# Second-pass messages multiplied out of PSUM, and the round for wide tiles in the middle of the convolutions, in a graph network kernel

**Profile.** The page is one execution under the profiler, slowest core; times in us unless marked ns, Lnnn a source line. Parts: engine busy times, 40 slices in busy tenths (PEclk is TensorE's granted clock), DMA queues, the critical chain, the costliest instruction groups (busy, mean ns, idle before and its releaser), DMA issues.

```text
span 3783.6 us, 65145 instructions
## 1 busy us (share of the span) xinstructions
PE 2571.5 (68%) x15050; PEld 1747.5 (46%) x15051; DVE 1862.7 (49%) x4062; ACT 1421.2 (38%) x2631; POOL 2559.8 (68%) x2545
## 2 busy tenths in 40 slices
PE   1788888868888885888888889952221124556348
PEld 1466666645555554544444444431111113555248
DVE  7555555555555566533333333333332334666448
ACT  3333333230000002422222222229877777777600
POOL 4577777467777760677777777746777777777730
PEclk9898998969999897999999999985555556877669
DMA  4233333335555551798889888877655556777358
GB/s 116 66 102 102 102 102 99 101 117 175 168 176 172 169 185 65 237 307 289 287 281 296 284 288 291 283 243 274 218 184 200 202 184 226 265 267 254 111 174 265
DMA packets 339095, 749.99 MB, mean 198 GB/s; under 512 B 66424, under 2 KB 130268, under 8 KB 333856
## 3 DMA queue, kind: packets, MB, share of 16 engines
q1 hardware_dynamic: 242656, 497.83, 38.0%
q0 software_dynamic: 93440, 218.82, 19.4%
q10 hardware_dynamic: 2880, 32.11, 2.2%
HBM read 465.29 MB, written 283.22 MB: 198 GB/s over the span
## 4 chain that ended last, share of the span: by engine, by line
POOL 35%; PE 33%; issue 14%; DVE 7%; DMA 6%; DVEq 3%; ACT 3%; SPq 0%; POOLq 0%; ACTq 0%
POOL m_tab L824 18%; PE PS L1562 9%; POOL arena L792 8%; POOL H L792 8%; PE PS L1572 8%; PE PS L1755 3%; DMA m_tab<-Q,pos_i 3%; PE PS L1635 2%; PE PS L1558 2%; DMA Q<-base_tab 1%; PE PS L1734 1%; PE PS L1739 1%; PE PS L1617 1%; DVEq L1149 1%; PE PS L1725 1%
## 5 line engine op out<-in xcount | busy, mean ns | idle before, releaser
L792 POOL DMA_INDIRECT Q<-h_tab,src_i x960 | 954.4, 994 | 398.1 <-issue 272.9
L824 POOL DMA_INDIRECT m_tab<-Q,pos_i x784 | 837.9, 1069 | 275.0 <-issue 232.3
L1764 PE MATMUL PS<-ident,arena 128*128 128x128 f32 x784 | 195.9, 398 | 695.6 <-DVE arena L1462 611.6
L792 POOL DMA_INDIRECT H<-p_tab,src_i x400 | 383.2, 958 | 235.6 <-issue 119.4
L1572 PE MATMUL PS<-Q 128*128 x2684 | 420.2, 302 | 147.1 <-DVE arena L1141 67.9
L997 ACT ACTIVATE arena<-PS,LB 128x512 f32<-128x512 f32 x392 | 247.8, 683 | 719.9 <-PE PS L1739 717.1
L1764 PEld LDWEIGHTS PS<-ident,arena 128*128 128x128 f32 x784 | 128.8, 200 | 755.9 <-issue 532.5
L1572 PEld LDWEIGHTS PS<-Q 128*128 128x128 f32 x2684 | 355.6, 205 | 230.5 <-issue 226.7
L792 POOL DMA_INDIRECT arena<-p_tab,src_i x384 | 365.1, 951 | 117.0 <-issue 115.5
L1739 PE MATMUL PS<-arena,WC 128*128 128x512 f32 x784 | 369.9, 594 | 0.0
L1734 PE MATMUL PS<-H,Q 128*128 x1464 | 355.3, 385 | 0.0
(11 more groups left out here) (232 smaller groups left out, 4356.6 us busy)
## 6 DMA issues: line engine op xcount, KB each, us to landing
z_tab<-arena SPq DMA_DIRECT2D x196, 512.0 KB
Q<-z_tab SPq DMA_DIRECT2D x196, 512.0 KB, 6.3
Q<-m_tab SPq DMA_DIRECT2D x234, 264.0 KB, 3.9
arena<-in_edge_t SPq DMA_DIRECT2D x196, 256.0 KB, 3.5
m_tab<-arena SPq DMA_DIRECT2D x48, 792.0 KB
m_tab<-src_i SPq DMA_DIRECT2D x112, 264.0 KB
arena<-dst_tab SPq DMA_DIRECT2D x196, 128.0 KB, 4.4
count_tab<-Q SPq DMA_DIRECT2D x11, 1568.0 KB
```

The lines of the kernel that those rows point to most:

```text
L792: nc.gpsimd.indirect_dma_start(row(s, k), None, table, bass.IndirectOffsetOnAxis(src_i[:, t:t + 1], 0)).then_inc(landed[s], 16)
L824: nc.gpsimd.indirect_dma_start(m_tab, bass.IndirectOffsetOnAxis(pos_i[:, t:t + 1], 0), mrow[:, s, k, :], None).then_inc(ms.scattered[s], 16)
L1764: ins = turn(PS[:, 2 + q, t * P:(t + 1) * P], msg_t[:, q, t * P:(t + 1) * P], ident[:])
```

**Timings so far.**

- median of 3 runs: 3792.48 us (3784.37 to 3803.76)
- profiled execution: 3785.41 us, its span 3783.6 us
- busy share of the span: PE 68%, DVE 49%, ACT 38%, POOL 68%
- chain that ended last: POOL 35%, PE 33%, issue 14%, DVE 7%, DMA 6%
- convolution 1, 2: about 60 to 740 us, 780 to 1440 us
- pass 1, pass 2: about 1555 to 2520 us, 2540 to 3641 us
- ACT, one pass over 128 x 512 in 2600 to 3200 us: sigmoid and abs 803 ns, exp and ln 617 ns, row copy out of PSUM 574 ns
- DVE, same stretch: scaling 540 ns, max-and-add 684 ns, multiply 681 ns

**Task.**

```python
def _sage_conv(x, src, dst, W_nbr, W_root, b):
    msgs = x[src]
    summed = jax.ops.segment_sum(msgs, dst, num_segments=N)
    deg = jax.ops.segment_sum(jnp.ones((src.shape[0], 1), x.dtype), dst, num_segments=N)
    agg = summed / jnp.maximum(deg, 1.0)
    return agg @ W_nbr + x @ W_root + b

h = jnp.maximum(_layernorm(x, axis=-1), 0.0)
h1 = jax.nn.relu(_sage_conv(h, src, dst, W1_nbr, W1_root, b1))
x = x + _sage_conv(h1, src, dst, W2_nbr, W2_root, b2)
h = jnp.maximum(_layernorm(x, axis=-1), 0.0)
z = jnp.concatenate([h[src], h[dst], edge_attr_128], axis=1) @ W.T + b
mean = jnp.mean(z, axis=0)
var = jnp.mean(jnp.square(z - mean), axis=0)
z = (z - mean) * jax.lax.rsqrt(var + 1e-5) * gamma + beta
msg = jax.nn.sigmoid(z[:, :128]) * jax.nn.softplus(z[:, 128:])
out = x + h + zeros.at[src].add(msg)
```

**Change tried.** In pass 2, VectorE's scaling and ScalarE's copies of the rows are gone. ScalarE computes gate, absolute value, ReLU, exp and ln. TensorE transposes the gate into one PSUM bank and the ReLU into another, on which it then adds the transposed logarithm by a float32 product with the identity (relu + ln(1 + exp(-abs)) is the softplus). VectorE copies the gate rows out of PSUM and multiplies them with the other bank straight into the rows to be scattered; it also copies the column of source indices. In VectorE's order the one-hots and sums of sorted rows stand ahead of the message. In the convolutions the round for wide tiles stands behind the ninth iteration instead of the first, and the waits and the loads of counts around it follow.

```diff
--- before.py
+++ after.py
@@ -45,7 +45,7 @@
     RZ = 8
     DITER = NG // RZ
     MR = 10
-    LAG, AHEAD = 10, 4
+    LAG = 10
     PER = 2 * MR
     MID = 15
     MIDS = FIRST // PER
@@ -67,6 +67,8 @@
     CD = [2, 4]
     CITER = ITEMS + 1
     PAIRS = (CITER - 2) // 2
+    HALFWAY = PAIRS // 2
+    SO_FAR = 2 * HALFWAY + 1
     BUILT = [0, 3, 6, 9, 12, 14, IT]
     FINAL = [0, 10, 20, 30, 40, NT, NT]
     MID_SORTS, MID_ROOTS, END_SORTS, END_ROOTS = 10, 5, 4, 2
@@ -273,7 +275,7 @@
         shot, a = carve(q_space, a, SD, GE)
         MSUM, a = carve(arena, 0, NT, F)
         soft, a = carve(arena, a, RZ, GE)
-        msg_t, a = carve(arena, a, 2, GE)
+        gate_rows, a = carve(arena, a, 2, GE)
         outs, _ = carve(q_space, 0, NI, NB * F)
         h_space = H[:].rearrange("p a b -> p (a b)")
         gate, a = carve(h_space, 0, RZ, GE)
@@ -386,9 +388,9 @@
         norm.var, norm.root = sem("norm_var"), sem("norm_root")
         norm.ready = sem("norm_ready")
         ms = Sems()
-        ms.z_in, ms.act_step, ms.dve_step = ring("msg_z_in", RZ), sem("msg_act_step"), sem("msg_dve_step")
-        ms.abs_ready, ms.ln_ready, ms.soft_ready = sem("msg_abs_ready"), sem("msg_ln_ready"), sem("msg_soft_ready")
-        ms.msg_t_ready, ms.turned = sem("msg_t_ready"), sem("msg_turned")
+        ms.z_in, ms.act_step, ms.relu_ready = ring("msg_z_in", RZ), sem("msg_act_step"), sem("msg_relu_ready")
+        ms.abs_ready, ms.ln_ready = sem("msg_abs_ready"), sem("msg_ln_ready")
+        ms.gate_taken, ms.turned = sem("msg_gate_taken"), sem("msg_turned")
         ms.row_ready, ms.scattered, ms.pads_zeroed = (
             sem("msg_row_ready"), ring("msg_scattered", RZ), sem("msg_pads_zeroed"))
         sg = Sems()
@@ -486,15 +488,17 @@
 
             for s in range(CS):
                 slot(0, s, 0)
-            extra()
-            if written_out:
-                for b in range(PAIRS):
-                    for s in range(2 * CS):
-                        slot(1, s, b)
-            else:
-                with eng.Fori(0, PAIRS) as b:
-                    for s in range(2 * CS):
-                        slot(1, s, b)
+            for b0, b1 in ((0, HALFWAY), (HALFWAY, PAIRS)):
+                if written_out:
+                    for b in range(b0, b1):
+                        for s in range(2 * CS):
+                            slot(1, s, b)
+                else:
+                    with eng.Fori(b0, b1) as b:
+                        for s in range(2 * CS):
+                            slot(1, s, b)
+                if b0 == 0:
+                    extra()
             for s in range(CS):
                 slot(2, s, 0)
 
@@ -727,7 +731,7 @@
                 at = back8(d, s, 0)
                 if at:
                     g = group_of(*at)
-                    sp.wait_ge(ms.dve_step, g + 1)
+                    sp.wait_ge(ms.relu_ready, g + 1)
                     sp.wait_ge(ms.abs_ready, g + 1)
                     sp.dma_start(zin[:, s, :], square(z_tab, g)).then_inc(ms.z_in[s], 16)
                 if isinstance(d, int) and d == 0:
@@ -892,6 +896,10 @@
                 def conv_slot(part, s, b):
                     m, u = iteration(part, s, b), s % CS
                     jr, js = root_job(part, s - 2, b), sort_job(part, s - 1, b)
+                    if (part, s, b) == (1, 0, 0):
+                        act.wait_ge(dn.part[2], (c + 1) * len(PARTS))
+                        if c == 1:
+                            load_counts(1, 1)
                     if jr is not None:
                         act.wait_ge(root.product, jr + (1 + c * NT))
                         act.sem_inc(wait_done, 1)
@@ -924,10 +932,13 @@
                         act.wait_ge(dn.final, m + (2 + c * ITEMS))
                         act.wait_ge(dn.acc_summed, m + c * ITEMS)
                         take_acc().then_inc(dn.acc_taken, 1)
-                        if c == 1 and part == 1:
+                        if c == 1 and part == 1 and m + 1 != SO_FAR:
                             load_counts(m + 1, 1 - parity(part, s))
 
                 def conv_extra():
+                    if c == 0:
+                        act.wait_ge(dn.moved[1], 16 * (HALFWAY + 1))
+                    act.wait_ge(dn.acc_summed, SO_FAR + c * ITEMS)
                     with act.Fori(0, extra_rounds(act)):
                         for t in range(IT):
                             e = tick(act, evicted)
@@ -939,7 +950,7 @@
                         take_acc().then_inc(ex.taken, 1)
                     act.wait_ge(ex.summed, act.snap(act.snap(taken, min_val=1, max_val=NG * NT) + 1))
                     if c == 1:
-                        load_counts(1, 1)
+                        load_counts(SO_FAR, 1)
 
                 if c == 1:
                     for q in range(2):
@@ -1009,12 +1020,16 @@
 
             def gates(d, s):
                 act.wait_ge(ms.z_in[s], eight_of(d) * 16 + 16)
-                act.wait_ge(ms.msg_t_ready, group_of(d, s) + 1)
+                act.wait_ge(ms.turned, group_of(d, s) + 1)
                 nc.scalar.activation(gate[:, s, :], zin[:, s, 0:GE], ACT.Sigmoid, bias=bn[:, 10:11], scale=bn[:, 8:9])
 
             def size(d, s):
                 nc.scalar.activation(soft[:, s, :], zin[:, s, GE:2 * GE], ACT.Abs, bias=bn[:, 11:12], scale=bn[:, 9:10]
                                      ).then_inc(ms.abs_ready, 1)
+
+            def positive(d, s):
+                nc.scalar.activation(core[s], zin[:, s, GE:2 * GE], ACT.Relu, bias=bn[:, 11:12], scale=bn[:, 9:10]
+                                     ).then_inc(ms.relu_ready, 1)
 
             def small_power(d, s):
                 g = group_of(d, s)
@@ -1025,15 +1040,6 @@
                 g = group_of(d, s)
                 act.wait_ge(ms.act_step, g + 1)
                 nc.scalar.activation(soft[:, s, :], soft[:, s, :], ACT.Ln, bias=1.0).then_inc(ms.ln_ready, 1)
-
-            def take_rows(d, s):
-                g, q = group_of(d, s), s % 2
-                act.wait_ge(ms.turned, g + 3)
-                if not (isinstance(d, int) and d == 0):
-                    act.wait_ge(ms.scattered[s], eight_of(d) * (16 * GT))
-                nc.scalar.copy(mrow[:, s, :, 0:F], PS[:, 2 + q, :].rearrange("p (a b) -> p a b", b=F))
-                nc.scalar.copy(mrow[:, s, :, F:F + 1].rearrange("p a b -> p (a b)"), columns(src_f, g)
-                               ).then_inc(ms.row_ready, 1)
 
             def four(d, s, stage):
                 for n in range(SL):
@@ -1042,25 +1048,14 @@
                         stage(*at)
 
             def pass2(d, s):
-                def rows(n):
-                    at = back8(d, s + n, SL)
-                    if at:
-                        take_rows(*at)
                 if s % SL == 0:
-                    four(d, s, gates)
-                    rows(0)
-                    four(d, s, size)
-                    rows(1)
-                    four(d, s, small_power)
-                    rows(2)
-                    four(d, s, logarithm)
-                    rows(3)
+                    for stage in (gates, size, positive, small_power, logarithm):
+                        four(d, s, stage)
 
             act.wait_ge(norm.ready, 1)
-            act.wait_ge(ms.pads_zeroed, 1)
-            act.sem_inc(ms.row_ready, 2)
+            act.sem_inc(ms.relu_ready, RZ)
             act.sem_inc(ms.abs_ready, RZ)
-            in_eights(act, SL, pass2)
+            in_eights(act, 0, pass2)
 
 
         @block.vector
@@ -1295,7 +1290,7 @@
 
                 def conv_extra():
 
-                    dve.wait_ge(dn.built, (IT if c == 0 else DT) + HR)
+                    dve.wait_ge(dn.built, (SO_FAR * IT if c == 0 else DT) + HR)
                     step(v.memset(past_key, 0.0))
                     with dve.Fori(0, extra_rounds(dve)) as x:
                         it = dve.snap(x % ITEMS, min_val=0, max_val=ITEMS - 1)
@@ -1441,44 +1436,30 @@
                 if not (isinstance(j, int) and j < SD - 1):
                     add_sum(k * PER + (base + o - SD + 1), (o + 1) % SD)
 
-            def scale_z(d, s):
-                g = group_of(d, s)
-                dve.wait_ge(ms.z_in[s], eight_of(d) * 16 + 16)
-                v.tensor_scalar(core[s], zin[:, s, GE:2 * GE], bn[:, 9:10], bn[:, 11:12],
-                                ALU.mult, ALU.add).then_inc(ms.dve_step, 1)
-
-            def soften(d, s):
-                g = group_of(d, s)
-                dve.wait_ge(ms.ln_ready, g + 1)
-                dve.wait_ge(ms.dve_step, g + (RZ + 1))
-                v.scalar_tensor_tensor(soft[:, s, :], core[s], 0.0, soft[:, s, :], ALU.max, ALU.add
-                                       ).then_inc(ms.soft_ready, 1)
-
             def message(d, s):
 
                 g, q = group_of(d, s), s % 2
-                dve.wait_ge(ms.soft_ready, g + 1)
-                dve.wait_ge(ms.turned, g + 1)
```

(46 more changed lines are left out.)

**Outcome.** The kernel now needs 1.3% less time.

The changed kernel takes 3742.12 us (median of 8 runs, 3730.95 to 3749.68) against 3790.44 us before (8 runs). The ratio is 0.9865, 95% interval 0.9846 to 0.9883. By the ratio that is 51 us faster, by the medians 48 us. The profiled execution took 3735.45 us, its span is 3733.7 us, against 3783.6 us before.

What follows compares the result with a forecast made beforehand. GpSimd's queue of indirect DMAs was taken to bound the kernel in pass 2 and the convolutions. Pass 2 gives 0, the convolutions 14 and 5 us: 3792 - 19 = about 3773 us, 8 times in 10 between 3742 and 3808.

Steps and rivals of the forecast that it cites:

- GpSimd bounds pass 2: Second pass: 784 scatters take 837.9 us busy plus 232.3 us of issue gaps in about 1,073 us, so GpSimd never rests.
- Net nothing in pass 2, because no scatter is removed: Second pass: the scatters stay at 1.37 us each, 5.5 us per group of 512 edges; net 0, give or take 8 us.
- a little less work: VectorE, second pass: gives up a scaling and two arithmetic passes for one copy and one multiply.
- The moved round gives back 19 us: Convolutions: GpSimd gathers on for 15 to 25 us of the 35 us round; 14 us back in the first, 5 in the second.
- TensorE has room for 1.9 us more per group, and its clock rises with the work: Second pass: TensorE, 45 of 200 us busy, or 121 beside the sorted sums, reaches 90% or more there; its clock should rise.
- The feared case: Beside the sorted sums: clock stays 0.81, 5.2 us per group become 6.4; kernel about 3817 us; slower overall had chance 0.18.
- The first scatter: Start of the second pass's scatters: the first row is ready at about the old time.

**Why the prediction was wrong.**

The forecast was 3773 us, 19 us less than the 3792 us it started from, all of it from the convolutions and nothing from pass 2. The kernel became 51 us faster by the ratio, all of it in pass 2 and nothing from the convolutions. So the direction was right by luck: the part that was to bring the gain brought none. The measured 3742.12 us lies at the lowest edge of the stated range, 3742 to 3808 us.

**The main cause.** In pass 2 GpSimd's indirect scatters set the pace, and in the kernel before they were held up by VectorE instructions whose tensor inputs all lie in SBUF. A scatter that began while such an instruction was under way was held nearly until it ended: 78.8 us in all beyond 969 ns each, 73.4 us of it by passes that read two tensors from SBUF and 5.1 us by the scaling, which reads one. The change computes max(x, 0) on ScalarE, adds the logarithm on TensorE, drops the scaling, and lets VectorE copy out of PSUM and multiply with one input in PSUM. That leaves 20.9 us, and the scatters' busy time falls from 837.9 to 779.7 us. The pass-2 part alone took 3733.66 us against 3788.31 us. Two extra VectorE passes per group in 120 groups cost 24.4 us more with both inputs in SBUF (3760.81 us) than with one in PSUM (3736.46 us), with the same VectorE time and the same granted clock (0.89). And in the kernel before, with the result of the max-and-add alone put into PSUM, where the multiply reads it, no VectorE pass removed and the clock unchanged at 0.83, the time fell from 3789.71 to 3777.45 us. The Trainium skill, page "SBUF — State Buffer", section "Who interferes with whom", says that a VectorE instruction with two SBUF inputs contends with a GpSimd instruction that reads SBUF. The traces agree for indirect DMAs: 81 of 88 scatters that began inside the two-input multiply were long, and 0 of 76 inside the multiply with a PSUM input.

**GpSimd bounds pass 2: right.** Before and after, it rests only in the gaps of about 0.3 us between scatters (275.0 and 275.2 us in all, the wait for the first one among them). That is why every nanosecond off a scatter came through to the end.

**Net nothing in pass 2, because no scatter is removed: the step that failed.** With no scatter removed, the forecast kept the 837.9 us for 784 scatters as they were, so it took 1069 ns (1.37 us with the gap behind it) as the fixed cost of a scatter, and put at nothing what VectorE's passes add to it. But 1069 ns is a mean over scatters of 0.97 us and others of up to 1.51 us, and after the change it was 995 ns. The view of the tile shows it in the trace of the kernel before (duration ns min/median/max, then first and last start us):

```profile
L824 POOL DMA_INDIRECT m_tab<-Q,pos_i x784: 965/969/1506, 2565.4 to 3641.0; - x196
```

A median of 969 under a mean of 1069 says that some of them take much longer than the others. 784 times 100 ns is 78 us that do not belong to the scatter itself. The forecast weighed VectorE's passes by their time alone ("a little less work"), and not by where their inputs lie.

**The moved round gives back 19 us: wrong, it gave nothing.** With the round for wide tiles in the middle of both convolutions as the only change, the kernel took 3791.29 us against 3788.31 us. The forecast held that in the middle TensorE, a little faster than the gathers, has emptied most of the six row buffers, so that GpSimd can gather on for 15 to 25 us of the round. In fact 3 were full when TensorE came to the round in the middle of the first convolution (5 near the start), and TensorE took 35.0 us from the group before the round to the one behind it instead of 30.1 us. GpSimd gathered on for some 12 us and then stood still for 22.6 us (24.4 us before). In the second convolution it stood still for 22.0 us, where it had been 10.5 us near the start. A GpSimd that hardly waits shows that buffers come free in time, not that they are empty.

**TensorE has room for 1.9 us more per group, and its clock rises with the work: right.** The granted clock went from 0.50 to 0.78 from 2600 to 2800 us, that is from the lower of its two levels (1.2 GHz) to a mixture with the upper one (2.4 GHz), and from 0.81 to 0.91 from 3200 to 3400 us; the scatters waited only 5.2 us for rows in all. The feared case, TensorE falling behind beside the sorted sums, did not occur. Its price was worked out too high as well: of the 5.2 us per group that were divided by 0.81, 3.3 us had been measured at that clock already, which gives about 5.7 us per group and not 6.4. The first scatter came 31.0 us after the statistics instead of 30.8 us, also as forecast.

**What to carry to other kernels.**

When GpSimd's indirect DMAs set the pace, compare the median with the mean of their duration; if they differ, look in the timeline at what VectorE was running when the long ones began. Give each large VectorE pass beside them an input in PSUM, for instance by leaving it in the bank where TensorE puts it; to cut it down to a single SBUF input is not enough, as the scaling shows. A result written to PSUM does not help either: the max-and-add with its result in PSUM and both inputs in SBUF held 94 scatters. Treat all such passes at once, since a pass that remains catches the scatters that another one lets go. And before time is moved to a place where buffers "should be empty", count in the trace how many are full there.

**What the runs showed of the hardware that was not expected.**

A held scatter takes longer by the time that the VectorE instruction still had to run, less about 0.13 us. In the run of the full change with two extra passes per group, both inputs in SBUF, by the time left of the pass when the scatter began:

```
left of the pass, ns    scatters   mean time beyond 969 ns
50 to 150                  8          3 ns
150 to 250                 15         70 ns
250 to 350                 12        172 ns
350 to 450                 27        287 ns
450 to 550                 15        369 ns
550 to 650                 15        477 ns
650 to 760                 26          0 ns
```

The last line is a pass that began about when the scatter did, or just after it: the scatter isn't disturbed then. The pass is, a little: the 21 extra passes that began within about 25 ns of a scatter took 722 ns on average and up to 746 ns, against 692 ns. With one input in PSUM no such pass was longer. Beside the multiply with a PSUM input, 122 scatters of the same run were longer by at most 2 ns on average, whatever was left of it. The Trainium skill, page "SBUF — State Buffer", section "Who interferes with whom", also infers that a tensor_tensor does not stall descriptor generation, since that needs the write interface. Here indirect DMAs, which read their row indices from SBUF, were held by it, so for them that inference does not stand; plain DMAs from GpSimd were not tried.

The number of SBUF inputs does not decide it alone. The scaling pass of the kernel before has a single tensor input, in SBUF like its output, and 29 of the 38 scatters that began inside it were long, by about 0.18 us each, 5.1 of the 78.8 us. A max-and-add with two SBUF inputs followed at once in all 29 cases, but it was the scaling that held them: each was longer by the time left of the scaling less 0.125 to 0.134 us, as with the extra passes above, while the pass behind still had some 0.6 us to run. It is the same where the next pass begins only when the scaling is over, as here in the kernel with the max-and-add's result in PSUM (0.31 us of the scaling left, the scatter 0.18 us longer than 969 ns):

```profile
3339.28 0.54 DVE L1447 TENSOR_SCALAR H<-Q,bn 128x512 f32<-128x512 f32 x1
3339.52 1.15 POOL L824 DMA_INDIRECT m_tab<-Q,pos_i  x1 [0.31 <-issue]
3339.83 0.70 DVE L1455 SCALAR_TENSOR_TENSOR PS<-WAB,arena 128x512 f32<-128x512 f32 x1
```

The 9 that were not long began in the first 0.1 us of the scaling. What makes a pass with one SBUF input hold a scatter here, while the extra passes and the multiply with one input in SBUF and the other in PSUM did not, was not tried.
